# Lookups cut at places of each table's own, with one-hots in half buffers

## What was changed

Each of the eight tables cuts the 2,048 samples at places of its own: first 144 + 16k columns, then 240 + 16k, then four of 328 and the rest (128 to 352). There are 56 lookups in place of 64; the first eight have 144, 160, ... 256 columns. Lookups are sorted by their first sample, and each is done four segments before the products that first need it: one in segment 0, two in each of segments 1 to 3, one in 4, none in 5 to 7, then one in eight of about every ten segments. The one-hot of a lookup is made in two halves of its chunks, in three half buffers in place of two whole ones. A half is made once the half three before it has been used. The ids of a lookup come in one to three pieces, in five buffers in place of eight. The clearing of the two diag tiles comes later on VectorE. The first ids lie in tiles that are used later, and the result of a lookup is written in one or two pieces.

```diff
-WANTED = 8
+WANTED = 5
 DENSE = 4
 
 
-def lookup_at(t, s):
-
-    u = SEGS * (t % 2) + s
-    return (t // 2 + 1) * NS + u if u < NS and t // 2 + 1 < BLOCKS else None
+
+SEG = P // SEGS
+WIDE = 328
+MAX_WIDE = 352
+
+
+def cuts_of(k):
+    first = 144 + 16 * k
+    second = first + 240 + 16 * k
+    return (0, first, second) + tuple(second + WIDE * i for i in range(1, 5)) + (BATCH,)
+
+
+LOOKS = tuple(sorted((a, b, k) for k in range(NS) for a, b in zip(cuts_of(k), cuts_of(k)[1:])))
+LOOKUPS = len(LOOKS)
+
+LEAD = 4
+HELD = FEAT_TILES * P
+HALF_CH = MAX_CH // 2
+HALVES = 3
+
+
+def lookups_at(t, s):
+
+    return [v for v in range(NS, LOOKUPS) if LOOKS[v][0] // SEG - LEAD == SEGS * t + s]
+
+
+def lookups_until(t, s):
+
+    return sum(a < SEG * (SEGS * t + s + 1) for a, b, k in LOOKS)
+
+
+def id_pieces(v):
+
+    a, b, k = LOOKS[v]
+    return [(j, max(a, j * BS) - j * BS, min(b, (j + 1) * BS) - j * BS, max(a, j * BS) - a)
+            for j in range(a // BS, (b - 1) // BS + 1)]
+
+
+def ids_come(v):
+
+    return sum(16 * len(id_pieces(i)) for i in range(NS + (v - NS) % WANTED, v + 1, WANTED))
...
-        onehot = [sb(f"onehot{i}", [CP, MAX_CH, BS], F32R) for i in range(2)]
+        onehot = [sb(f"onehot{i}", [CP, HALF_CH, MAX_WIDE], F32R) for i in range(HALVES)]
         table_hi = sb("table_hi", [CP, sum(CH) * D], F32R)
         table_lo = sb("table_lo", [CP, sum(CH) * D], F32R)
-        wanted = [sb(f"wanted{i}", [P, BS], I32) for i in range(WANTED)]
-        first_ids = sb("first_ids", [NS, BS], I32)
-        first_ids_f = sb("first_ids_f", [NS, BS])
+        wanted = [sb(f"wanted{i}", [P, MAX_WIDE], I32) for i in range(WANTED)]
...
+        def first_wanted(v):
+
+            if v < 6:
+                return diag[v // 3][0:CP, v % 3 * BS:v % 3 * BS + LOOKS[v][1]]
+            return (pairs if v == 6 else h2)[0:CP, 0:LOOKS[v][1]]
+
         def look_bank(v):
-            return mlp if v < NS and v % 2 else look
+            return mlp if v < 2 * NS and v % 2 else look
 
         block = ctx.enter_context(nc.Block())
 
         @block.sync
         def _(sp):
             def load_wanted(v):
-                if v >= WANTED:
-                    sp.wait_ge(onehot_ready, v - WANTED + 1)
-                sp.dma_start(wanted[v % WANTED][:, :],
-                             small_ids[v // NS:v // NS + 1, v % NS, :].broadcast_to([P, BS]))\
-                    .then_inc(wanted_in[v % WANTED], 16)
+                if v >= NS + WANTED:
+                    sp.wait_ge(half_ready, 2 * (v - WANTED + 1))
+                i, k = (v - NS) % WANTED, LOOKS[v][2]
+                for j, first, end, at in id_pieces(v):
+                    sp.dma_start(wanted[i][:, at:at + end - first],
+                                 small_ids[j:j + 1, k, first:end].broadcast_to([P, end - first]))\
+                        .then_inc(wanted_in[i], 16)
...
-            for v in range(NS, NS + WANTED - 1):
+            for v in range(NS, NS + WANTED):
                 load_wanted(v)
...
-                    v = lookup_at(t, s)
-                    if v is not None and v + WANTED - 1 < LOOKUPS:
-                        load_wanted(v + WANTED - 1)
+                    for v in lookups_at(t, s):
+                        if v + WANTED < LOOKUPS:
+                            load_wanted(v + WANTED)
...
-                at = v // NS % 2 * JT * FT
-                nc.scalar.activation(feats[:, at:at + JT * FT].rearrange("d (b w) -> d w b", w=W)[:, 1 + v % NS, :],
-                                     look_bank(v)[:, 0:BS], ACT.Copy)\
-                    .then_inc(look_read, 1)
+                a, b, k = LOOKS[v]
+                slot = feats[:, :].rearrange("d (b w) -> d w b", w=W)[:, 1 + k, :]
+                for first in sorted({a, b - b % HELD} if a // HELD < (b - 1) // HELD else {a}):
+                    end = min(b, first - first % HELD + HELD)
+                    last = nc.scalar.activation(slot[:, first % HELD:first % HELD + end - first],
+                                                look_bank(v)[:, first - a:end - a], ACT.Copy)
+                last.then_inc(look_read, 1)
...
-            def one_hot(v):
+            def half_one_hot(j):
+                v, half = j // 2, j % 2
+                a, b, k = LOOKS[v]
                 if v < NS:
                     dve.wait_ge(first_wanted_ready, v + 1)
-                    wants = wanted[v][0:CP, :].bitcast(F32)
+                    wants = first_wanted(v)
                 else:
-                    dve.wait_ge(wanted_in[v % WANTED], 16 * ((v - NS) // WANTED + 1))
-                    wants = wanted[v % WANTED][0:CP, :]
-                if v >= 2:
-                    dve.wait_ge(look_full, v - 1)
-                h = CH[v % NS]
-                for c in range(row_nos_at(h), row_nos_at(h) + h):
-                    made = nc.vector.tensor_scalar(onehot[v % 2][:, c - row_nos_at(h), :], wants,
-                                                   row_no[:, c:c + 1], None, ALU.is_equal)
-                made.then_inc(onehot_ready, 1)
+                    dve.wait_ge(wanted_in[(v - NS) % WANTED], ids_come(v))
+                    wants = wanted[(v - NS) % WANTED][0:CP, 0:b - a]
+                if j >= HALVES:
+                    freed = j - HALVES
+                    dve.wait_ge(look_full if freed % 2 else half_used, freed // 2 + 1)
+                n = CH[k] // 2
+                at = row_nos_at(CH[k]) + half * n
+                for c in range(n):
+                    made = nc.vector.tensor_scalar(onehot[j % HALVES][:, c, 0:b - a], wants,
+                                                   row_no[:, at + c:at + c + 1], None, ALU.is_equal)
+                made.then_inc(half_ready, 1)
+
+            def one_hots_after(v):
+                for j in (2 * v + HALVES, 2 * v + HALVES + 1):
+                    if j < 2 * LOOKUPS:
+                        half_one_hot(j)
...
-            nc.vector.tensor_copy(first_ids_f[:, :], first_ids[:, :]).then_inc(first_ids_ready, 1)
-            for i in range(2):
-                nc.vector.memset(diag[i][:, :], 0.0).then_inc(diag_ready, 1)
+            nc.vector.tensor_copy(h2[0:NS, :], pairs_t[0:NS, 0:BS].bitcast(I32)).then_inc(first_ids_ready, 1)
             dve.wait_ge(row_no_ready, 1)
-            one_hot(0)
-            one_hot(1)
+            for j in range(HALVES):
+                half_one_hot(j)
             second_part(1)
             second_part(0)
-            one_hot(2)
+            one_hots_after(0)
             second_part(2)
-            one_hot(3)
+            one_hots_after(1)
             second_part(3)
-            one_hot(4)
-            one_hot(5)
+            one_hots_after(2)
+            dve.wait_ge(half_ready, 6)
+            nc.vector.memset(diag[0][:, :], 0.0).then_inc(diag_ready, 1)
+            one_hots_after(3)
             second_part(5)
+            one_hots_after(4)
             second_part(4)
-            one_hot(6)
-            one_hot(7)
+            dve.wait_ge(half_ready, 12)
+            nc.vector.memset(diag[1][:, :], 0.0).then_inc(diag_ready, 1)
+            one_hots_after(5)
             second_part(7)
             second_part(6)
-            one_hot(NS)
-            one_hot(NS + 1)
+            one_hots_after(6)
+            one_hots_after(7)
             for k in range(NS):
                 dve.wait_ge(lo_ready[k], 1)
             dve.wait_ge(look_full, NS)
@@ -492,9 +549,8 @@
 
             for t in range(TILES):
                 for s in range(SEGS):
-                    v = lookup_at(t, s)
-                    if v is not None and NS < v < LOOKUPS - 1:
-                        one_hot(v + 1)
+                    for v in lookups_at(t, s):
+                        one_hots_after(v)
                     if s == 0 and t >= 1:
                         make_table(t - 1)
...
             def look_up(v):
-                k = v % NS
-                if v == k and k in WHOLE_FIRST:
+                a, b, k = LOOKS[v]
+                whole = v < NS and k in WHOLE_FIRST
+                if whole:
                     pe.wait_ge(raw_in[k], 32)
-                elif v == k or v == NS + k and k in WHOLE_FIRST:
+                elif v < 2 * NS:
                     pe.wait_ge(hi_ready[k], 1)
                     pe.wait_ge(lo_ready[k], 1)
-                pe.wait_ge(onehot_ready, v + 1)
-                if v >= NS:
+                if v > 2 * NS:
                     pe.wait_ge(look_read, v)
                 elif v >= 2:
                     pe.wait_ge(look_read, v - 1)
-                if v == k and k in WHOLE_FIRST:
-                    for c in range(CH[k]):
-                        last = nc.tensor.matmul(look_bank(v)[:, 0:BS], raw_table(k)[:, c * D:(c + 1) * D],
-                                                onehot[v % 2][:, c, :].bitcast(F32), start=(c == 0), stop=(c == CH[k] - 1))
-                else:
-                    for c in range(CH[k]):
-                        for part in (table_hi, table_lo):
```

(49 more changed lines are left out.)

## What the kernel has to compute

```python
e = jnp.stack([tbl_f[ids[:, f]] for f in range(26)], axis=1)        # 2048 x 26 x 128
combined = jnp.concatenate((dense[:, None, :], e), axis=1)
interactions = jnp.einsum('bfd,bgd->bfg', combined, combined)
iu, ju = jnp.triu_indices(27, k=1)
z = jnp.concatenate((dense, interactions[:, iu, ju]), axis=1)
h = jnp.concatenate([z, dense], axis=1)                             # 2048 x 607
h = jnp.maximum(h @ W_top1 + b_top1, 0.0)                           # 512
h = jnp.maximum(h @ W_top2 + b_top2, 0.0)                           # 256
y = h @ W_top3
```

## The kernel as it stood

| what | before |
|---|---|
| median of 3 runs | 399.14 us (399.07 to 399.34) |
| profiled execution, its time | 399.3 us |
| its span | 397.5 us |
| TensorE busy | 389.0 us (98%) |
| TensorE weight load | 375.6 us (94%) |
| VectorE busy | 244.7 us (62%) |
| ScalarE busy | 224.5 us (56%) |
| GpSimd busy | 276.1 us (69%) |
| one-hots on VectorE | 528 instructions, 164.4 us |
| split lookups on TensorE (L542) | 992 matmuls |
| chain that ended last | TensorE 96%, ScalarE 3% |

### Its profile

One profiled execution on the slowest core, in us unless ns is written; L12 is line 12 of the kernel. 1 busy time (PEld: TensorE's weight loads), 2 busy tenths in 40 slices (PEclk: granted clock), 3 DMA queues, 4 the chain that ended last, 5 costly groups with the idle time before them and its releaser, 6 DMA issues.

```text
span 397.5 us, 8481 instructions
## 1 busy us (share of the span) xinstructions
PE 389.0 (98%) x3272; PEld 375.6 (94%) x3272; DVE 244.7 (62%) x683; ACT 224.5 (56%) x473; POOL 276.1 (69%) x296
## 2 busy tenths in 40 slices
PE   8998999999999999999999999999999999999998
PEld 6787899999999999999999999999999999999896
DVE  6699769473774937476593847558385746913421
ACT  3555576555673755467375546637554664747462
POOL 6778777777777777777777777777777777776000
DMA  8996633233333323334232333323233222221000
GB/s 182 258 259 140 168 88 85 68 88 80 74 90 77 82 68 88 80 75 93 74 82 65 86 77 82 87 73 81 72 82 87 55 55 60 54 55 47 2 2 0
DMA packets 24596, 33.98 MB, mean 85 GB/s; under 512 B 8590, under 2 KB 18342, under 8 KB 24557
## 3 DMA queue, kind: packets, MB, share of 16 engines
q0 software_dynamic: 9216, 18.89, 19.3%
q1 hardware_dynamic: 13260, 14.41, 14.6%
q10 hardware_dynamic: 2080, 0.15, 0.5%
HBM read 33.41 MB, written 0.01 MB: 84 GB/s over the span
## 4 chain that ended last, share of the span: by engine, by line
PE 96%; ACT 3%; issue 1%; POOL 0%; DVE 0%; POOLq 0%
PE look L542 27%; PE prod L572 27%; PE mlp L590 10%; PE turn L553 8%; PE mlp L601 6%; PE look L537 4%; PE mlp L592 3%; PE mlp L542 2%; PE mlp L609 2%; PE prod L520 2%; PE mlp L582 1%; ACT feats L304 1%; ACT diag L319 1%; PE prod L663 1%; PE turn L670 1%
## 5 line engine op out<-in xcount | busy, mean ns | idle before, releaser
L276 POOL DMA_INDIRECT rows<-in_tbl,ids x288 | 275.2, 956 | 88.7 <-issue 85.4
L417 DVE TENSOR_SCALAR onehot<-wanted,row_no 125x256 fp32r<-125x256 int32 (+1 forms) x528 | 164.4, 383 | 17.5 <-PE look L542 13.1
L319 ACT ACTIVATE diag<-prod 27x216 f32<-27x216 f32 x256 | 87.5, 342 | 136.6 <-PE prod L572 134.3
L572 PE MATMUL prod<-feats 128*123 128x108 f32 x1024 | 119.8, 270 | 2.0 <-ACT feats L304 2.0
L572 PEld LDWEIGHTS prod<-feats 128*123 128x123 f32 x1024 | 115.3, 187 | 2.8 <-ACT feats L304 2.6
L542 PE MATMUL look<-onehot,table_hi 125*128 125x256 f32 x462 | 117.6, 293 | 0.0
L542 PE MATMUL look<-onehot,table_lo 125*128 125x256 f32 x462 | 112.9, 282 | 0.0
L445 DVE TENSOR_SCALAR h<-mlp,b_sb 128x128 f32<-128x128 f32 x86 | 24.9, 346 | 118.0 <-PE mlp L592 73.8
L542 PEld LDWEIGHTS look<-onehot,table_lo 125*128 125x128 f32 x462 | 88.4, 191 | 0.0
L542 PEld LDWEIGHTS look<-onehot,table_hi 125*128 125x128 f32 x462 | 88.2, 191 | 0.0
L304 ACT ACTIVATE feats<-turn 128x512 f32<-128x512 f32 (+1 forms) x80 | 78.3, 1019 | 1.2
(11 more groups left out here) (56 smaller groups left out, 166.3 us busy)
## 6 DMA issues: line engine op xcount, KB each, us to landing
wanted<-in_small_ids SPq DMA_DIRECT2D x56, 128.0 KB, 3.1
rows<-in_tbl,ids POOLq DMA_INDIRECT x288
feats<-in_tbl SPq DMA_DIRECT2D x7, 448.0 KB
dense<-in_dense_rows SPq DMA_DIRECT2D x16, 64.0 KB, 3.2
w_sb<-in_w_pairs SPq DMA_DIRECT2D x1, 702.0 KB
table<-in_tbl SPq DMA_DIRECT2D x1, 560.0 KB
w_sb<-in_w SPq DMA_DIRECT2D x1, 512.0 KB
feats<-in_tbl SPq DMA_DIRECT2D x7, 52.0 KB
```

Of the source, the lines that this page charges most:

```text
L276: gp.indirect_dma_start(rows[:, q % SLOTS_OF_ROWS, f * D:(f + 1) * D], None, large_tables[g + f], bass.IndirectOffsetOnAxis(ap=ids[:, t, g ...
L319: last = nc.scalar.activation(diag[t % 2][W * i:W * i + SLOTS, s * SEG_GROUPS * SLOTS:(s + 1) * SEG_GROUPS * SLOTS], prod_part(prod[s % 2] ...
L417: made = nc.vector.tensor_scalar(onehot[v % 2][:, c - row_nos_at(h), :], wants, row_no[:, c:c + 1], None, ALU.is_equal)
L572: last = nc.tensor.matmul(prod[s % 2][0:OWN, to:to + GS * SLOTS], own, group.rearrange("d (s w) -> d s w", w=W)[:, :, 0:SLOTS], start=True ...
```

## Timing with the edit

New time over old: 1.022, so slower.

| | before | changed |
|---|---|---|
| median | 399.4 us (399.04 to 400.59) | 408.42 us (406.55 to 411.21) |
| ratio | | 1.022 (95% interval 1.0189 to 1.0251) |
| profiled span | 397.5 us | 409.4 us |
| VectorE busy | 244.7 us | 225.9 us |
| one-hots | 528 instructions | 462 instructions |

The changed kernel is 2.2% slower. Its runs are spread by TensorE's clock: those with a mean granted clock of 1.00 took 406.6 us, the others (0.987 to 0.996) 408.0 to 411.2 us. The profiled one had 0.987, so its span holds more than the median does. A second profiled run of the same kernel, at a clock of 1.00, has a span of 404.7 us.

A forecast was written before the change was run, and what follows sets the result against it. TensorE was taken to bound the kernel. Start -1.3, lookups +1.3, stalls in 8 tiles +4.8 and tile 1 +3.2 gave +8 us, put at +6.5 for partly overlapping waits: 405.6 us, range 399.5 to 409.5.

The forecast's parts named there:

- 1.5 us were taken off because waits might overlap: Whole kernel: the terms summed to +8 us, put at +6.5 as the waits may partly overlap.
- The start, forecast 1.3 us shorter: Start: TensorE's part falls about 4.7 us, but VectorE is full there, so the start is only about 1.3 us shorter.
- The wait in tile 1, forecast 3.2 us: Tile 1: no lookup follows in the next segment, so TensorE's stall for the pairs is near 3 us: +3.2 us.
- The wait of 0.6 us in each of 8 more tiles, 4.8 us: First segment's half one-hots wait for its lookup's end; pairs near +5.2, TensorE at +4.6: 0.6 us stall in 8 tiles.
- The lookups, forecast +1.3 us: Behind the start: 56 lookups of 256 columns become 48 with 14,784 columns, 110.6 us before and 111.9 after.
- the same line: Lookup matmuls: time estimated as 13 ns fixed in each plus its columns at 2.4 GHz, from 119 ns at 256 columns.

## Looking back

### Why the prediction was right in its sum and wrong in some of its terms

The forecast was 405.6 us (399.5 to 409.5) and slower; 408.42 us was measured, and 406.5 us in the runs at full clock, against 399.4 before. The main cause: TensorE bounds the kernel, the change takes work off it only in the start, where VectorE sets the pace, and behind the start it adds to its work and to its waits. In the profiled run at full clock it loses 7.2 us: 2.9 us of lookups, 2.9 us of waiting in tile 1 for the pairs and the addition behind them, 2.5 us where no lookup covers ScalarE, 0.8 us of other late pairs and one-hots and 0.3 us not traced, less 1.5 us at the start and 0.7 us of an old wait. That the sum came so near is in part luck: 4.8 us were forecast for waits that came to 0.8, 1.6 us of narrow lookups and 2.5 us of ScalarE were left out, and 1.5 us were taken off because waits might overlap.

Two variants of the changed kernel part the loss. With each tile's table of pairs ahead of the one-hots in VectorE's queue the kernel took 403.2 and 404.4 us at full clock (404.9 was the median of all four runs), 3.3 to 4.5 us over the kernel before in place of 7.1: the order of the queue is worth 2.6 to 3.8 us. With that order, and the lookups cut and placed as before the change, it took 401.4 us at full clock, 1.5 over the kernel before: the cuts and places cost 2 to 3 us more, what they save in the start taken off. The last 1.5 us lie with the half one-hots and what else changed beside the cuts; the start of that kernel is longer. How the 2 to 3 us divide among narrow lookups, ScalarE and the start is read from the traces. A clock that falls to half in some runs adds up to 4.6 us.

**The start, forecast 1.3 us shorter: right.** The first products began at 40.25 us and not at 41.76. TensorE was busy 33.9 us before them in place of 36.6, so its work fell by more, but VectorE was busy 4.00 of 4 us at 36 to 40 us, and TensorE 2.09.

**The wait in tile 1, forecast 3.2 us: right in size, in part by luck.** The half one-hots queued ahead of the table do hold the pairs back where no lookup covers the wait. TensorE stood still from 74.78 to 77.43 us, and the segment lost 3.2 us, 2.9 at full clock. But the pairs were ready at 76.78, a wait of 2.0 us where the sum had 3.05, and the next 0.6 us went to an addition of two blocks of the first layer's weights, which VectorE does right behind the pairs and which the sum did not name. With the table of that tile alone moved ahead of the one-hots the kernel took 405.0 us, 1.5 less, and the wait was 0.9 us: the addition had stayed behind them.

**The wait of 0.6 us in each of 8 more tiles, 4.8 us: wrong.** All late pairs and one-hots behind tile 1 came to 0.8 us. The mechanism is there, its size was off. With the half buffers alone, the lookups cut and placed as before (256 columns, one in each segment), TensorE did wait for the pairs in 12 tiles, which cost 0.7 us each, and the kernel took 411.3 us; with each table ahead of the one-hots in VectorE's queue it took 401.6 us (median, 401.4 at full clock). A fourth half buffer, with the one-hots queued one half further ahead, left it at 411.7. Counted from the end of the first segment's lookup, the sum had the half one-hots done at +2.1 us, the pairs at +5.2 and TensorE back at +4.6. In tile 2 of the changed kernel that lookup ends at 95.56 us, the one-hots at 97.02 (+1.5), the pairs at 99.76 (+4.2) and TensorE's second lookup at 100.11 (+4.55). So TensorE's side was right and VectorE was 1.0 us sooner, which turns 0.6 us too late into 0.35 us in time. After a lookup of 256 columns TensorE would be back at +4.06, and with the half buffers alone it does wait.

VectorE's 1.0 us has three parts. The sum left about 0.5 us between the lookup's end and the first one-hot behind it, and the measured end leaves 0.2. I took four one-hots of 328 columns for 1.55 us, 0.39 each, since I had reckoned about 1 ns for each further column. One does last that long, but they overlap, and eight follow one another in 2.55 us, 0.32 each; and a column costs half of what I reckoned: the shortest of 256 columns took 334 ns and the shortest of 328 columns 372 ns in like stretches, 0.53 ns a column. And I took the table and pairs for 3.1 us from one tile of the kernel before, in which the small copy between them took 0.47 us. In most tiles, before and after, it takes 0.25, and the whole 2.8. Changed kernel, 94 to 97 us (ns min/median/max), and before, 105 to 108 us; then the small copy in the 16 tiles of before:

```profile
L467 DVE TENSOR_SCALAR onehot<-wanted,row_no x8: 372/386/455, 94.5 to 96.6; 125x328 fp32r<-125x328 int32 x8
```

```profile
L417 DVE TENSOR_SCALAR onehot<-wanted,row_no x8: 334/348/545, 105.2 to 107.2; 125x256 fp32r<-125x256 int32 x8
```

```profile
L435 DVE COPY table<-table x16: 253/254/493, 62.9 to 386.2; 128x169 f32<-128x169 f32 x16
```

The Trainium skill, "VectorE: DVE Perf Modes", section "The perf-mode tier table (the rule you actually need)", gives tensor_scalar on fp32 in SBUF the 2x mode; at two results a cycle and the 0.96 GHz of the page's section "Specifications" that is an estimate of 0.52 ns a column. The trace, whose operands are int32 in and fp32r out, agrees with 0.53.

**The lookups, forecast +1.3 us: too small, it was +2.9.** 448 columns moved from the start to behind it, as I had reckoned, and 328 columns cost 150 ns a matmul, as forecast. But I went on below 256 columns with the same line. The narrow last lookups do not follow it (chain of the changed kernel; widths 288, 160 and 128):

```profile
341.29 2.11 PE look L603 x16
...
364.48 1.75 PE look L603 x16
...
370.87 2.18 PE look L603 x20
```

The first is on the line, 132 ns a matmul. The other two are both 109 ns a matmul. The line, 13 ns plus the columns at 2.4 GHz, would give 80 and 66. The four lookups under 240 columns at the end take 7.4 us and not 5.8, 1.6 us more. The Trainium skill, "TensorE: Matmul & The Clock Gate", section "LDWEIGHTS (loading the stationary operand)", gives a weight load as its columns over 1.2 GHz, an estimate of 107 ns for the 128 of each table chunk. The trace is near it, with 109, though no run here shows that the weight load is what sets this pace.

**What the sum did not hold: 2.5 us of ScalarE.** At the end of a tile TensorE turns the rows of the next tile and ScalarE copies them to feats, and the next products need all of them. Where a lookup follows the turns it covers the copies. After the change tiles 1, 6 and 11 end without one (chain of the changed kernel, end of tile 6):

```profile
201.55 1.72 PE prod L634 x16
...
204.72 1.49 ACT feats L350 x2
206.21 0.04 issue
```

From the end of these products at 203.27 us to the next tile's at 206.25 the chain goes through ScalarE's copies, and the segment loses 0.7 us. The trace names ScalarE in two of the three waits and nothing in the first. It was not tried by itself, but with the half buffers kept and the lookups back in every segment, all three waits are gone.

**And the clock.** Its fall to 0.50 at 40 us and again at 78 us, 4.7 us between two profiled runs of the changed kernel, was in no term. It came behind gaps of TensorE, 0.5 to 1.2 us each in the start and 2.6 us in tile 1. The Trainium skill, "TensorE: Matmul & The Clock Gate", section "What's actually happening", says that the clock is released by activity and falls back without it; the rows agree in so far as it falls behind idle time here. But in the other profiled run TensorE was as idle (busy 2.12 of 4 us at 36 to 40 us, and a wait of 2.6 us in tile 1) and the clock stayed at 1.00; with the gaps of the start filled three of four runs still had a mean clock of 0.996, and with only the table of tile 0 moved four of four had 1.00. What sets off the fall in one run and not in another stays open.

### What to carry to other kernels

An instruction that waits for the end of the current step delays all that stands behind it in its engine's queue. Another buffer does not help if it is spent on queueing work further ahead, so that the wait stays where it was: here, with lookups of 256 columns, the order alone was worth 9.7 us, a fourth buffer used in that way nothing. When a forecast lays one engine's time against another's, a margin of 0.6 us needs the pace at which instructions follow one another, not the length of one, and the median of many tiles, not one tile. Pieces of uneven width leave steps with two and steps with none, and the steps with none uncover whatever the work had been hiding, so look at what ends last in a step without it. When the bounding engine's columns stay the same, fewer and wider pieces win only a fixed cost in each, and the narrow remainders can give that back.

### What the runs showed of the hardware

- A matmul of split parts took 150 ns at 328 columns, 132 at 288, 119 at 256 and 113 at 240, which is 13 ns plus its columns at 2.4 GHz. Narrower ones stayed near 110 ns: 111 at 192 and 109 at 160 and 128 columns. The chain shows two of them, of 240 columns (the run at full clock) and of 192 (the changed kernel's other run):

```profile
42.68 1.80 PE look L603 x16
```

```profile
356.75 1.77 PE look L603 x16
```

- A one-hot on VectorE costs 0.53 ns for each further column (334 ns for 256, 372 ns for 328), so wide ones are cheap there: eight took 2.52 us at 256 and 2.55 us at 328.
- TensorE's clock fell to half in some runs of one program and not in others, after the same idle time (busy 2.09 and 2.12 of 4 us), for 406.2 to 411.2 us of the same kernel; in the experiments the runs of the kernel before on the same chips all had 1.00.
